# Attention kernel: half of the probability tiles turned by a transposing DMA in place of TensorE and PSUM

## What was changed

The odd units (1, 3, 5, 7 of each pair) are no longer transposed by TensorE. ScalarE writes their float16 high part and VectorE the remainder as queries by keys, `half_hi` and `half_lo` in SBUF, each 128x1024 in one instruction, and SyncE issues two transposing DMAs that write them to the places in `pt_hi` and `pt_lo`. There is one `half_hi` and one `half_lo`, so each is written again only when its transfer has landed. Even units go as before. `spread` now shares `o_sb`, and `o_hi` and `o_lo` keep 7 slots in place of 8.

```diff
         pt_hi = sb("pt_hi", [P, 2, 2, MT, CH], F16)
         pt_lo = sb("pt_lo", [P, 2, 2, MT, CH], F16)
+        half_hi = sb("half_hi", [P, NR], F16)
+        half_lo = sb("half_lo", [P, NR], F16)
...
-        spread = sb("spread", [P, CH])
         o_sb = sb("o_sb", [P, CH])
-        o_hi = sb("o_hi", [P, 2, CT, CH], F32R)
-        o_lo = sb("o_lo", [P, 2, CT, CH], F32R)
+        o_hi = sb("o_hi", [P, 2 * CT - 1, CH], F32R)
+        o_lo = sb("o_lo", [P, 2 * CT - 1, CH], F32R)
...
@@ -475,6 +480,10 @@

             return (c, p - back) if p >= back else (c - 1, p - back + CP)

+        def o_slot(c, kt):
+
+            return c % 2 * (CT - 1) + kt if kt < CT - 1 else 2 * (CT - 1)
+
         def x_load(sp, c, ct):

...
                              ).then_inc(q_doubled[par][hh], 16)
                 sp.dma_start(q_y[other, par, hh, :].bitcast(F32), q_x[own, par, hh, :].bitcast(F32)
                              ).then_inc(q_doubled[par][hh], 16)
+
+        def move(sp, pair, par, k):
+
+            at = (slice(None), par, k // NT, slice(None), slice((k % NT) * P, (k % NT + 1) * P))
+            wait(sp, pv_sum, pair - 1)
+            sp.sem_inc(loads, 1)
+            sp.wait_ge(half_hi_done, 4 * pair + k // 2 + 1)
+            sp.sem_inc(loads, 1)
+            sp.dma_start_transpose(pt_hi[at], half_hi[:, :]).then_inc(hi_moved, 16)
+            sp.wait_ge(half_lo_done, 4 * pair + k // 2 + 1)
+            sp.sem_inc(loads, 1)
+            sp.dma_start_transpose(pt_lo[at], half_lo[:, :]).then_inc(lo_moved, 16)

         with nc.Block() as block:
...
                 def chunk(c):
                     for p in range(CP):
                         pair = CP * c + p
+                        if there(pair - 1, PAIRS):
+                            move(sp, pair - 1, (p - 1) % 2, 7)
                         if there(pair + 1, PAIRS):
                             k_load(sp, *((c, p + 1) if p + 1 < CP else (c + 1, 0)))
...
                             x_load(sp, c + 1, 0)
                             x_load(sp, c + 1, 1)
                         cc, mo = tile_at(c, p)
+                        if there(pair, PAIRS):
+                            move(sp, pair, p % 2, 1)
                         if there(cc * CT + mo, TILES):
                             sp.wait_ge(proj_done, cc * CT + mo + 1)
                             sp.dma_start(p_scr[cc, mo], proj[:, :]).then_inc(proj_stored, 16)
+                        if there(pair, PAIRS):
+                            move(sp, pair, p % 2, 3)
                         if there(pair + 1, PAIRS):
                             q_double(sp, pair + 1, (p + 1) % 2)
+                        if there(pair, PAIRS):
+                            move(sp, pair, p % 2, 5)
                         if p == 2 and there(c + 1, CHUNKS):
                             x_load(sp, c + 1, 2)
                             x_load(sp, c + 1, 3)
...
                         pe.wait_ge(o_lo_done, CP * cc + kt + 1)
                         for n, (w, a) in enumerate(((wp_hi, o_hi), (wp_lo, o_hi), (wp_hi, o_lo))):
                             mm = nc.tensor.matmul(g_ps[:, :], w[:, kt, mo * P:(mo + 1) * P],
-                                                  a[:, cc % 2, kt, :],
+                                                  a[:, o_slot(cc, kt), :],
                                                   start=(kt == 0 and n == 0), stop=(kt == CT - 1 and n == 2))
                     if half:
                         mm.then_inc(proj_sum, 1)
...
                                                   start=(n == 0), stop=(n == 1))
                     mm.then_inc(scores_ready, 1)

-                def turn(unit, k):
-                    pe.wait_ge(exp_done, unit + 1)
+                def turn(pair, k):
+
+                    if k % 2:
+                        return
+                    pe.wait_ge(exp_done, PU * pair + k + 1)
                     for half in range(2):
-                        wait(pe, pt_lo_done, 2 * unit - 1 + half)
+                        wait(pe, pt_lo_done, PU * pair + k - 1 + half)
                         for i in range(MT // 2):
                             m = half * (MT // 2) + i
...
                     pair = CP * c + p
                     if part == 0:
                         pe.wait_ge(v_landed[p % 2], 32 * (CP // 2 * c + p // 2) + 32)
-                        pe.wait_ge(pt_lo_done, 2 * PU * (pair + 1))
+                        pe.wait_ge(pt_lo_done, PU * (pair + 1))
+                        pe.wait_ge(hi_moved, 16 * (4 * pair + 4))
+                        pe.wait_ge(lo_moved, 16 * (4 * pair + 4))
                         wait(pe, o_done, pair)
                     for mt in range(part * MT // 4, (part + 1) * MT // 4):
...

                     pair = CP * c + p
                     unit = PU * pair + k
+                    if k % 2:
+                        act.wait_ge(exp_done, unit + 1)
+                        wait(act, half_lo_done, 4 * pair + k // 2)
+                        wait(act, hi_moved, 16 * (4 * pair + k // 2))
+                        nc.scalar.mul(half_hi[:, :], probs[:, 1, :], P_SCALE).then_inc(half_hi_done, 1)
+                        return
                     if k == 0:
                         wait(act, pv_sum, pair - 1)
                     for half in range(2):
-                        act.wait_ge(turned, 2 * unit + half + 1)
+                        act.wait_ge(turned, unit + half + 1)
                         nc.scalar.mul(
                             pt_hi[:, p % 2, k // NT, half * (MT // 2):(half + 1) * (MT // 2),
...
                     if k == 0:
                         wait(act, inv_done, pair - 1)
                     act.wait_ge(shift_done, unit + 1)
-                    wait(act, turned, 2 * unit - 2)
+                    if k % 2:
+                        wait(act, half_lo_done, 4 * pair + k // 2)
+                    else:
+                        wait(act, turned, unit)
                     nc.scalar.activation(probs[:, k % 2, :], s_ps[k % 2][:, :], ACT.Exp,
                                          bias=shift[:, k % 2:k % 2 + 1],
...
                                 if p2 == 0:

                                     wait(act, proj_sum, CT * (c2 - 1))
-                                nc.scalar.copy(o_hi[:, c2 % 2, p2, :], o_sb[:, :]).then_inc(o_hi_done, 1)
+                                elif p2 == CT - 1:
+                                    wait(act, proj_sum, CT * c2)
+                                nc.scalar.copy(o_hi[:, o_slot(c2, p2), :], o_sb[:, :]).then_inc(o_hi_done, 1)
                             if k == 6 and there(pair - 1, PAIRS):
                                 act.wait_ge(spread_sum, 2 * pair)
-                                wait(act, o_done, pair - 1)
-                                nc.scalar.copy(spread[:, :], g_ps[:, :]).then_inc(spread_done, 1)
+                                wait(act, o_lo_done, pair - 1)
+                                nc.scalar.copy(o_sb[:, :], g_ps[:, :]).then_inc(spread_done, 1)

                 for i in range(2 * CT):
...
                                                    op1=ALU.subtract).then_inc(q_lo_done, 1)

                 def pt_split(c, p, k):
-                    unit = PU * (CP * c + p) + k
+                    pair = CP * c + p
+                    unit = PU * pair + k
+                    if k % 2:
+                        dve.wait_ge(half_hi_done, 4 * pair + k // 2 + 1)
+                        wait(dve, lo_moved, 16 * (4 * pair + k // 2))
+                        nc.vector.scalar_tensor_tensor(
+                            out=half_lo[:, :], in0=probs[:, 1, :], scalar=P_SCALE, in1=half_hi[:, :],
+                            op0=ALU.mult, op1=ALU.subtract).then_inc(half_lo_done, 1)
+                        return
                     for half in range(2):
-                        dve.wait_ge(pt_hi_done, 2 * unit + half + 1)
+                        dve.wait_ge(pt_hi_done, unit + half + 1)
                         at = (slice(None), p % 2, k // NT, slice(half * (MT // 2), (half + 1) * (MT // 2)),
                               slice((k % NT) * P, (k % NT + 1) * P))
...
                                 half = slice(k * (CH // 2), (k + 1) * (CH // 2))
                                 o = nc.vector.scalar_tensor_tensor(
                                     out=o_sb[:, half], in0=pv_ps[:, half], scalar=f_sb[:, p2, p2:p2 + 1],
-                                    in1=spread[:, half], op0=ALU.mult, op1=ALU.mult)
+                                    in1=o_sb[:, half], op0=ALU.mult, op1=ALU.mult)
                                 if k == 1:
                                     o.then_inc(o_done, 1)
                             if k == 1 and there(pair - 1, PAIRS):
...
```

More of the change, by code:

```diff
@@ L449, in attention @@
         pt_lo_done = sem("pt_lo_done")
+        half_hi_done = sem("half_hi_done")
+        half_lo_done = sem("half_lo_done")
+        hi_moved = sem("hi_moved")
+        lo_moved = sem("lo_moved")
```

(4 more changed lines are left out.)

## The program it belongs to

```python
Q = _conv(x, Wq, 1)
K = _conv(x, Wk, r)          # r = 2
V = _conv(x, Wv, r)
...
attn = jnp.einsum('bhnd,bhmd->bhnm', Qh, Kh) * scale + bias
attn = jax.nn.softmax(attn, axis=-1)
out = jnp.einsum('bhnm,bhmd->bhnd', attn, Vh)
out = out.transpose(0, 1, 3, 2).reshape(b, c, h, w)
p = _conv(out, Wproj, 1)
...                          # p normalized per channel over batch and space
y = x + p
...                          # y normalized per position over channels
```

## The kernel as it stood

| | |
|---|---|
| time, median of 3 runs | 4701.77 us |
| span of the profiled execution | 4702.7 us |
| PE busy | 4464.1 us (95%) |
| DVE busy | 3535.1 us (75%) |
| ACT busy | 3037.9 us (65%) |
| POOL busy | 1190.4 us (25%) |
| DMA moved | 507.57 MB, mean 108 GB/s |

### Its profile

How to read it: one execution, slowest core, us unless ns; L and a number is a source line. 1 busy time by engine, 2 the same in 40 slices (tenths; PEclk the granted TensorE clock), 3 DMA queues, 4 the chain that set the end, 5 groups by cost and what they waited for, 6 DMA issues and landing times. The chain is left out here.

```text
span 4702.7 us, 83800 instructions
## 1 busy us (share of the span) xinstructions
PE 4464.1 (95%) x25752; PEld 3238.9 (69%) x25752; DVE 3535.1 (75%) x5152; ACT 3037.9 (65%) x5235; POOL 1190.4 (25%) x1442
## 2 busy tenths in 40 slices
PE   7999997899999999999999999999999999999787
PEld 6787875677777777777777777777777777777332
DVE  2202012888888888888888888888888888888699
ACT  2101011777777777777777777777777777777687
POOL 5444441111111112121111111111111222111443
PEclk9999998999999999999999999999999999999898
DMA  4322223223322322332233222332232233222797
GB/s 138 85 67 76 75 76 94 95 92 101 99 90 94 103 92 90 98 103 92 90 94 103 92 90 93 100 99 90 94 103 92 90 96 105 92 90 72 262 348 261
DMA packets 278094, 507.57 MB, mean 108 GB/s; under 512 B 43408, under 2 KB 92560, under 8 KB 277904
## 3 DMA queue, kind: packets, MB, share of 16 engines
q1 hardware_dynamic: 225616, 480.62, 31.4%
q10 hardware_dynamic: 52288, 25.18, 2.2%
HBM read 346.30 MB, written 92.28 MB: 93 GB/s over the span
## 5 line engine op out<-in xcount | busy, mean ns | idle before, releaser
L686 ACT ACTIVATE pt_hi<-t_ps 128x512 f16<-128x512 f32 x2048 | 1111.9, 595 | 731.2 <-PE t_ps L594 641.9
L781 DVE TENSOR_REDUCE neg_max<-s_ps 128x1 f32<-128x1024 f32 x1024 | 1251.8, 1222 | 355.1 <-PE s_ps L582 336.1
L766 DVE SCALAR_TENSOR_TENSOR pt_lo<-t_ps,pt_hi 128x512 f16<-128x512 f32 x2048 | 1304.8, 678 | 39.9 <-ACT pt_hi L686 35.7
L698 ACT ACTIVATE probs<-s_ps,shift 128x1024 f32<-128x1024 f32 x1024 | 1142.5, 1116 | 126.4 <-DVE shift L785 57.0
L594 PE MATMUL t_ps<-ident,probs 128*128 128x128 f32 x8192 | 1081.9, 275 | 69.3 <-ACT probs L698 66.2
L594 PEld LDWEIGHTS t_ps<-ident,probs 128*128 128x128 f32 x8192 | 929.1, 141 | 280.9 <-DVE pt_lo L766 125.7
L855 POOL TENSOR_TENSOR inv_wide<-inv,ones 128x128 f32<-128x128 f32 x512 | 194.0, 400 | 2289.3 <-DVE inv L803 1241.1
L582 PE MATMUL s_ps<-k_sb,q_x 128*128 128x512 f32 x2048 | 695.9, 421 | 4.5 <-DMA q_y<-q_x 4.5
L582 PE MATMUL s_ps<-k_sb,q_y 128*128 128x512 f32 x2048 | 646.9, 397 | 0.0
L610 PE MATMUL pv_ps<-pt_hi,v_sb 128*64 128x512 f16 x4096 | 624.8, 385 | 0.0
L315 DVE TENSOR_TENSOR k_lo<-t_ps,k_hi 128x512 fp32r<-128x512 f32 x32 | 22.1, 692 | 628.1 <-ACT k_hi L271 628.1
(11 more groups left out here) (94 smaller groups left out, 6071.9 us busy)
## 6 DMA issues: line engine op xcount, KB each, us to landing
k_sb<-k_scr SPq DMA_DIRECT2D x256, 512.0 KB, 3.9
v_sb<-v_scr SPq DMA_DIRECT2D x128, 512.0 KB, 3.4
x_in<-x SPq DMA_DIRECT2D x63, 1024.0 KB, 7.8
x_in<-x SPq DMA_DIRECT2D x128, 256.0 KB, 3.4
q_x<-q_y SPq DMA_DIRECT2D x256, 128.0 KB, 2.2
q_y<-q_x SPq DMA_DIRECT2D x256, 128.0 KB, 2.3
p_scr<-proj SPq DMA_DIRECT2D x128, 256.0 KB, 2.0
p_in<-p_scr SPq DMA_DIRECT2D x32, 1024.0 KB, 7.3
```

What stands on the lines that cost most here:

```text
L686: nc.scalar.mul(pt_hi[:, p % 2, k // NT, half * (MT // 2):(half + 1) * (MT // 2), (k % NT) * P:(k % NT + 1) * P], t_ps[half].rearrange("p ...
L698: nc.scalar.activation(probs[:, k % 2, :], s_ps[k % 2][:, :], ACT.Exp, bias=shift[:, k % 2:k % 2 + 1], accum_out=sums[:, p % 2, k % NT, k ...
L766: nc.vector.scalar_tensor_tensor(out=pt_lo[at], in0=t_ps[half].rearrange("p (t n) -> p t n", n=P), scalar=P_SCALE, in1=pt_hi[at], op0=ALU. ...
L781: nc.vector.tensor_reduce(neg_max[:, b], s_ps[k % 2][:, :], AX.X, ALU.max, negate=True).then_inc(max_done, 1)
```

## Measured

Change in run time: -3.3%.

The changed kernel takes 4545.11 us (median of 4 runs, 4542.57 to 4549.11), the kernel before, run beside it, 4703.4 us. The ratio is 0.9665, with a 95% interval of 0.9651 to 0.9679: 158 us less, where about 300 us were forecast.

A forecast was written before the change was run, and what follows sets the result against it. With TensorE relieved, VectorE was to bound the attention stage: 24.0 us plus 1.3 us of waits make 25.3 us per pair, 2.4 us less over 128 pairs, about 300 us, giving 4400 us, between 4280 and 5080 us.

The forecast's parts named there:

- TensorE's load was the limit, and taking it off is the whole gain: Attention stage: TensorE sets the pace, busy 1179.88 of 1200 us, 27.2 us of each 27.7 us pair.
- 4.2 us less on TensorE per pair: Attention stage: half of the transposes' 366.1 us leaves TensorE, 4.2 us of each pair, leaving it 23.0 us.
- VectorE at 24.0 us per pair: Attention stage: single low-part passes at 1223 ns take 212 us where 221 were; VectorE goes from 24.2 to 24.0 us.
- VectorE as the limit, with 1.3 us of waits: Attention stage: VectorE becomes the limit; with 1.3 us for waits on order and buffers, a pair takes 25.3 us.
- A transfer that paces the stage, at about 5000 us: Transfer queue: 3.3 us a tile makes 30 us per pair, about 5000 us; chance 0.41 of slower by over 0.2%.
- the 2 us that the plain stores had bounded: Transposing transfers: a tile as 1024 half-size packets takes at most 2 us over 16 engines, estimated from plain stores.

## Looking back

### Why the prediction was right, and its gain twice too large

The kernel became 158 us faster because TensorE, which had been busy 27.2 of the 27.7 us that a pair of heads takes, lost 2.7 us of work per pair. The gain is half of the forecast because only 1.5 us of these became time: the other 1.2 us came back as waits between TensorE, VectorE and ScalarE. The forecast range, 4280 to 5080 us, was so wide that it held the result with the relief and the waits both mis-sized; that part was luck.

**TensorE's load was the limit, and taking it off is the whole gain: right.** With the change in place but the odd units also transposed on TensorE, for nobody, the kernel took 4740.95 us; without them it takes 4545.11 us. A pair of heads went from 27.7 to 26.2 us.

**4.2 us less on TensorE per pair: mis-sized.** Its busy time fell from 27.2 to 24.5 us, by 2.7 us. The forecast took half of the busy time of the transposes' group, 366.1 us in 347 units. But the busy times of neighbouring groups of matmuls overlap. In the timeline of the kernel before (start, us, engine, line, tile), eight transposes stand for 1.08 us, yet the projection's matmuls begin 0.83 us after the first:

```profile
2400.48 0.63 PE L582 MATMUL s_ps<-k_sb,q_y 128*128 128x512 f32 x2
...
2400.95 1.08 PE L594 MATMUL t_ps<-ident,probs 128*128 128x128 f32 x8
...
2401.78 0.47 PE L566 MATMUL g_ps<-x_hi,wq_hi 128*128 128x512 f32 x1
```

From 2000 to 3200 us this step from start to start was 0.88 us on average, 3.5 us for the four odd units of a pair, and not 4.2. A further part was lost at the even units, as in this timeline of the kernel after the change:

```profile
2413.89 0.63 PE L611 MATMUL s_ps<-k_sb,q_y 128*128 128x512 f32 x2
...
2414.53 1.09 PE L626 MATMUL t_ps<-ident,probs 128*128 128x128 f32 x8
...
2415.38 0.47 PE L595 MATMUL g_ps<-x_hi,wq_hi 128*128 128x512 f32 x1
```

Before, the transposes began 0.47 us after the start of the last scores, within their 0.63 us; now they begin 0.64 us after it, when the scores are through. Four times these 0.17 us are 0.7 us per pair, which leaves 2.8 us of relief: an estimate from these timelines, close to the 2.7 us measured. With a second buffer for the high part, half of the odd low part and no shift on VectorE, which together put TensorE back at 98% busy, a pair still held 24.2 us of TensorE's work, and not 23.0.

**VectorE at 24.0 us per pair: right as a load.** It measured 1101.96 us in 45.9 pairs, 24.0 us; a single pass of the low part over 128x1024 took 1235 ns where 1223 were assumed. ScalarE came to 20.4 us of a pair where 20.8 were forecast.

**VectorE as the limit, with 1.3 us of waits: wrong, and this is the other step that failed.** The pair stands 2.2 us above VectorE's load, and TensorE, at 24.5 us, stayed the fuller of the two. TensorE at 94% and VectorE at 92% wait for each other: at every even unit TensorE's transposes wait for maximum, shift and exponential (430.1 us at its weight loads in the run), and VectorE waits for scores (183.9 us). Taking 2.0 us per pair off VectorE by halving the odd low part gave 45 us, where 2.0 us on 128 pairs would be 256 us. Taking about as much off the chain to the exponential, by leaving out the shift, gave 67 us. A second buffer for the high part gave 26 us. All three together gave 210 us, more than their sum of 138, and brought the time to 4334.66 us. So the missing part lies in hand-overs between nearly full engines in a fixed order, of which none that was tried alone holds the pair: when one goes, another takes over part of its wait, as ScalarE's wait for the landing did (120.7 to 175.0 us without the shift). Moving TensorE's transposes behind its filler showed the same: their wait fell to 87.6 us, but ScalarE's wait for them rose from 176.0 to 455.3 us, and the time by 22 us. Which of the three gives most in combination was not separated; the two that lighten VectorE, by 4 us per pair together, were not run without the second buffer.

**A transfer that paces the stage, at about 5000 us: did not come.** From 2000 to 3200 us 368 tiles raised the DMA share to 0.77, from 0.33 with no transfers after the first chunk (46.6 pairs in the stretch). With the loads scaled to the 45.9 pairs of the changed kernel that is 0.445 x 1200 / 368 = 1.45 us of all 16 engines for a tile, under the 2 us that the plain stores had bounded. A tile held the queue 1.25 us, not 3.3, and landed 3.1 us after its issue; two of them fit into the 6.5 us between odd units. Without any transfers after the first chunk the kernel took 4485.87 us, so issue, landing and sharing together cost 59 us: the change gained 158 us with them and would have gained 218 us without. By the Trainium skill (VectorE: DVE Perf Modes, "The three transpose paths") a transpose by the DMA crossbar takes 1309 ns for one 128x128 block of bf16. Eight such blocks of float16 in one transfer landed 3.1 us after their issue here, well below eight times that, so the time of one block is no price for a longer transfer.

**The start of the stage gained nearly nothing.** The 1.5 us of a pair from 2000 to 3200 us would be 192 us on 128 pairs; 158 were measured. From its first exponential to its last the attention stage takes 3355.6 us where it took 3522.8, 167 us less; the other two stages took 5 us more in the profiled execution. The attention stage starts near 826 us, and up to 1200 us the changed kernel does 112 exponentials where the one before did 111. In the stretch 840 to 880 us (before, then after: busy us of PE, PEld, DVE, ACT and POOL, then granted clock, DMA share and GB/s) TensorE's granted clock averaged 0.83, so it was not at its upper level all the time, where before it was (1.00). In the 40 us ahead of that TensorE had been busy 19.4 us, and 21.1 us before the change.

```profile
840.00:880.00 40.00, 33.30 (x213) 24.07 (x214) 35.83 (x56) 29.72 (x54) 1.55 (x4) 1.00 0.38 119
```

```profile
840.00:880.00 40.00, 30.54 (x150) 19.98 (x152) 32.69 (x46) 27.17 (x44) 1.55 (x4) 0.83 0.76 156
```

What holds the start back was not tested.

### What to carry to other kernels

Price work taken off a pipelined engine by the step from its group's start to the start of the next, not by the group's busy time, and take even that as an upper bound: the half of the transposes removed here had 4.2 us of busy time per pair, 3.5 us by steps, and relieved TensorE by 2.7 us. Where the two fullest engines are left almost equally full (24.5 and 24.0 us here), expect a period above the larger load (26.2 us here), because waits in a fixed order hand over to each other; try several reliefs together before one is called useless. A transposing transfer can take work from TensorE at little cost when its landing fits between two uses of its buffer (3.1 us in 6.5 us here, at a cost of 59 us).

### What the runs showed of the hardware beside that

The transposing transfer holds its queue 1.23 to 1.25 us for a 128x1024 tile of float16, in single cases up to 4.2 us, and the queue carried 8 of them per pair beside all loads without pacing the stage (DMA share 0.77).

GpSimd's unchanged pass over 128x512 (`x_hi`) rose from 1292 to 1607 ns after the change; with no transfers after the first chunk it was 1884 ns, so the transfers do not explain it. The traces point to VectorE's new pass, which reads two tiles from SBUF (`half_lo`):

```profile
2051.82 1.29 POOL L895 TENSOR_TENSOR x_hi<-x_in,ones 128x512 fp32r<-128x512 f32 x1 [0.57 <-PE g_ps L595]
...
2054.42 2.67 POOL L895 TENSOR_TENSOR x_hi<-x_in,ones 128x512 fp32r<-128x512 f32 x1
...
2054.75 1.21 DVE L811 SCALAR_TENSOR_TENSOR half_lo<-probs,half_hi 128x1024 f16<-128x1024 f32 x1
```

From 1200 to 4000 us none of the 54 `x_hi` passes that `half_lo` does not overlap took over 1.31 us; the 54 that it overlaps took 1.86 us on average and up to 2.70 us. With `half_lo` halved, 0.51 us shorter, the longest `x_hi` in that time was 2.17 us. The time that GpSimd loses here is not on the path that sets the pair, as far as the waits show.
